# Last stage: the first image's residual added in PSUM by a matmul with a scaled identity, and later residuals loaded in the middle of an image

## The edit

For image 0 a float32 matmul pair with 256 times the identity adds the residual to `ps_w`, and ScalarE writes the finished first layer straight into `xr[0]`; VectorE then only takes the statistics. The tiles `add` and the add on VectorE stay for images 1 to 3. SyncE issues the residual loads of images 2 and 3 at step 8 of images 0 and 1; before, they stood after the third piece of image 0 was placed and after the last step of image 1.

```diff
@@ -1404,6 +1404,7 @@
             PIECES = 8
             ZR = H // PIECES
             norm = tile(ctx, "norm", [P, ZR * W], F32)
+            scaled = tile(ctx, "scaled", [P, P], F32)
             zs_hi = [tile(ctx, f"zs_hi{i}", [P, ZR, WP], F16) for i in range(2)]
             zs_lo = [tile(ctx, f"zs_lo{i}", [P, ZR, WP], F16) for i in range(2)]
             stats = tile(ctx, "stats2", [P, GROUPS, 6], F32)
@@ -1420,6 +1421,7 @@
 
             f_d = [sem(f"depthwise_loaded{i}") for i in range(2)]
             f_zero = sem("finish_borders_zeroed")
+            f_scaled = sem("scaled_identity_written")
             BORDERS = 2 + 4
             f_dhi = sem("depthwise_hi_split")
             f_dlo = sem("depthwise_lo_split")
@@ -1516,7 +1518,6 @@
                 load_x(1)
                 for k in range(3):
                     place(0, k)
-                load_x(2)
                 for b in range(B):
                     for n in range(GROUPS):
                         if (now := beside(b, n)) and n % 3 < 2:
@@ -1525,8 +1526,8 @@
                             place(*now)
                         if b or n:
                             store(GROUPS * b + n - 1)
-                    if b == 1:
-                        load_x(3)
+                        if n == 8 and b < 2:
+                            load_x(b + 2)
                 store(B * GROUPS - 1)
                 for k in range(3):
                     sp.wait_ge(f_st[k], 16 * B * GROUPS // 3)
@@ -1559,7 +1560,14 @@
                     s = slice(k * GN, (k + 1) * GN)
                     for i, (w, d) in enumerate(((wpw_hi, d_hi), (wpw_hi, d_lo), (wpw_lo, d_hi))):
                         for half in halves:
-                            mm = pe.matmul(ps_w[j % 2][half, 0:GN], w[:, half], d[e][:, s], start=(i == 0), stop=(i == 2))
+                            mm = pe.matmul(ps_w[j % 2][half, 0:GN], w[:, half], d[e][:, s], start=(i == 0),
+                                           stop=(i == 2 and p > 0))
+                    if p == 0:
+                        rows_ = xr[0][:].rearrange("p (r o) -> p r o", r=H // BR)[:, :, (6 * q + j) * W:(6 * q + j + 1) * W]
+                        for half in halves:
+                            mm = pe.matmul(ps_w[j % 2][half, 0:GN].rearrange("p (k r g) -> p r g k", k=PH, r=H // BR),
+                                           scaled[:, half], rows_.rearrange("p r (g k) -> p r g k", k=PH),
+                                           start=False, stop=True)
                     mm.then_inc(f_pw, 1)
 
                 def moments(p):
@@ -1595,6 +1603,8 @@
                             mm = pe.matmul(ps_c[m % 3][half, 0:GN], w[:, half], y[m % 2][:], start=(i == 0), stop=(i == 2))
                     mm.then_inc(f_cv, 1)
 
+                pe.wait_ge(f_x[0], 16)
+                pe.wait_ge(f_scaled, 1)
                 for q in range(TQ):
                     for j in range(6):
                         pointwise(0, q, j)
@@ -1622,8 +1632,14 @@
                 def pointwise_out(p, q, j):
                     n = GROUPS * p + 6 * q + j
                     act.wait_ge(f_pw, n + 1)
-                    if past(n - 1):
-                        act.wait_ge(f_x1, n - 1)
+                    if p == 0:
+                        rows_ = xr[0][:].rearrange("p (r o) -> p r o", r=H // BR)[:, :, (6 * q + j) * W:(6 * q + j + 1) * W]
+                        act.activation(rows_.rearrange("p r (g k) -> p r g k", k=PH),
+                                       ps_w[j % 2][:, 0:GN].rearrange("p (k r g) -> p r g k", k=PH, r=H // BR),
+                                       ACT.Identity, bias=vec(BPW), scale=UNSCALE).then_inc(f_add, 1)
+                        return
+                    if n > GROUPS + 1:
+                        act.wait_ge(f_x1, n - 1 - GROUPS)
                     act.activation(add[j % 2][:].rearrange("p (r g k) -> p r g k", r=H // BR, k=PH),
                                    ps_w[j % 2][:, 0:GN].rearrange("p (k r g) -> p r g k", k=PH, r=H // BR),
                                    ACT.Identity, bias=vec(BPW), scale=UNSCALE).then_inc(f_add, 1)
@@ -1709,9 +1725,15 @@
                         return rows_[:, :, q * (6 * W) + j * W:q * (6 * W) + (j + 1) * W]
 
                     def taken(j):
-                        dve.wait_ge(f_x1, GROUPS * p + 6 * q + j + 1)
+                        if p:
+                            dve.wait_ge(f_x1, GROUPS * (p - 1) + 6 * q + j + 1)
                         dve.bn_stats(stats[:, q * 6 + j, :], x1(j)).then_inc(f_bn, 1)
 
+                    if p == 0:
+                        for j in groups:
+                            dve.wait_ge(f_add, 6 * q + j + 1)
+                            taken(j)
+                        return
                     for j in groups:
                         dve.wait_ge(f_add, GROUPS * p + 6 * q + j + 1)
                         dve.tensor_tensor(x1(j), x1(j), add[j % 2][:].rearrange("p (r w) -> p r w", w=W),
@@ -1774,7 +1796,7 @@
                     dve.tensor_tensor(zs_lo[n % 2][:, :, 1:1 + W], norm[:].rearrange("p (h w) -> p h w", h=ZR),
                                       zs_hi[n % 2][:, :, 1:1 + W], ALU.subtract).then_inc(f_zlo, 1)
 
-                dve.wait_ge(f_x[0], 16)
+                dve.tensor_scalar(scaled[:], ident[:], WSCALE, None, ALU.mult).then_inc(f_scaled, 1)
                 for q in range(TQ):
                     first_layer(0, q, range(6))
                 moments(0)
```

## The computation

```python
x = x + _L0(_gn(x))     # ... out = _conv(out, w_dw, 3, groups=C); out = _bn(out, ..); out = _conv(out, w_pw, 0)
x = x + _L1(_gn(x))     # x1, x2 = halves of the channels
# y_res  = depthwise 3x3 of x1 with kernels made from mean(x1)
# y_stat = conv 3x3 of x2 with w_static
# einsum('nchw,oc->nohw', concat(y_res, y_stat), w_fuse) + b_fuse
def _gn(v, G=32):       # mean and variance over a group of 4 channels and all pixels of an image
    ...
```

## Baseline

| what | before |
|---|---|
| span of the profiled execution | 2721.6 us |
| TensorE, VectorE, ScalarE, GpSimd busy in the whole span | 89%, 79%, 59%, 34% |
| pointwise part of image 0 (first depthwise load to last statistics) | 2257.6 to 2302.0 us |
| first matmul of `ps_y` in the last stage | 2315.1 us |
| load of a residual image, 4608 KB, issue to landing (median of 3) | 16.1 us |
| load of a depthwise eighth, 576 KB | 4.4 us |
| store of a step's output, 192 KB | 2.6 us |
| placing of a piece in `z`, 147 KB a transfer | 2.9 us |

### One profiled run, no edit

One profiled execution on the slowest core, in us unless ns is written; L12 is line 12 of the kernel. 1 busy time (PEld: TensorE's weight loads), 2 busy tenths in 40 slices (PEclk: granted clock), 3 DMA queues, 4 the chain that ended last, 5 costly groups with the idle time before them and its releaser, 6 DMA issues. The chain is left out here.

```text
span 2721.6 us, 77448 instructions
## 1 busy us (share of the span) xinstructions
PE 2418.3 (89%) x31302; PEld 1465.3 (54%) x31302; DVE 2142.0 (79%) x3864; ACT 1599.1 (59%) x3015; POOL 918.4 (34%) x906
## 2 busy tenths in 40 slices
PE   0289999999999999999999999958898893899899
PEld 0145555555555555555555555535555551566576
DVE  4768888888888888888888888858888866678683
ACT  1147777677777677777777777634444543455453
POOL 1224444444444444444444444442222212000000
PEclk9989999999999999999999999979999996899899
DMA  7134444444444444444444444467777746754742
GB/s 254 73 73 117 117 117 116 115 114 117 112 116 115 115 115 115 115 115 116 114 116 117 117 117 117 109 142 177 199 190 189 196 132 222 204 142 131 214 117 85
DMA packets 277604, 366.88 MB, mean 135 GB/s; under 512 B 178401, under 2 KB 229569, under 8 KB 275713
## 3 DMA queue, kind: packets, MB, share of 16 engines
q1 hardware_dynamic: 272688, 359.43, 50.7%
q10 hardware_dynamic: 4560, 2.50, 0.4%
HBM read 141.22 MB, written 78.64 MB: 81 GB/s over the span
## 5 line engine op out<-in xcount | busy, mean ns | idle before, releaser
L952 POOL TENSOR_TENSOR p_lo<-p,p_hi 128x512 f16<-128x512 f32 x576 | 681.4, 1183 | 886.6 <-ACT p_hi L871 729.4
L870 ACT ACTIVATE p<-ps 128x512 f32<-128x512 f32 x576 | 344.0, 597 | 130.2 <-PE ps L749 125.6
L1027 DVE TENSOR_REDUCE mx<-ps 128x8 f32<-128x512 f32 x576 | 388.5, 689 | 17.2 <-PE ps L718 8.4
L871 ACT ACTIVATE p_hi<-ps 128x512 f16<-128x512 f32 x576 | 340.6, 591 | 0.0
L1584 PE MATMUL ps_y<-z,wd_hi 128*64 128x384 f16 x864 | 286.1, 332 | 11.6 <-DMA z<-zs_lo 11.6
L655 PE MATMUL ps_l<-slab_hi,wl_hi 128*128 128x384 f16 x864 | 287.8, 333 | 0.0
L657 PE MATMUL ps_l<-slab_hi,wl_lo 128*128 128x384 f16 x864 | 287.0, 332 | 0.0
L656 PE MATMUL ps_l<-slab_lo,wl_hi 128*128 128x384 f16 x864 | 286.8, 332 | 0.0
L1584 PE MATMUL ps_y<-z,ws_hi 128*64 128x384 f16 x864 | 286.3, 332 | 0.0
L1584 PE MATMUL ps_y<-z,wd_lo 128*64 128x384 f16 x864 | 285.9, 331 | 0.0
L1584 PE MATMUL ps_y<-z,ws_lo 128*64 128x384 f16 x864 | 285.7, 331 | 0.0
(11 more groups left out here) (197 smaller groups left out, 6258.3 us busy)
## 6 DMA issues: line engine op xcount, KB each, us to landing
qblk<-qblk SPq DMA_DIRECT2D x192, 384.0 KB, 5.3
local_d<-loc SPq DMA_DIRECT2D x48, 416.0 KB, 4.9
attn_d<-o_t SPq DMA_DIRECT2D x48, 416.0 KB, 5.7
o_in<-attn_d SPq DMA_DIRECT2D x128, 156.0 KB, 4.3
l_in<-local_d SPq DMA_DIRECT2D x128, 156.0 KB, 3.9
x_rows<-in_x SPq DMA_DIRECT2D x39, 480.0 KB, 6.2
xb<-in_x SPq DMA_DIRECT2D x8, 2304.0 KB, 17.5
kz_hi<-k_hi SPq DMA_DIRECT2D x192, 96.0 KB, 2.5
```

Of the source, the lines that this page charges most:

```text
L870: act.activation(p32[w % SLOTS][:], ps_2[w % 2][:], ACT.Exp)
L871: act.activation(p_hi[w % SLOTS][:], ps_2[w % 2][:], ACT.Exp).then_inc(s_exp, 1)
L952: pool.tensor_tensor(p_lo[w % SLOTS][:], p32[w % SLOTS][:], p_hi[w % SLOTS][:], ALU.subtract).then_inc(s_plo, 1)
L1027: dve.tensor_reduce(mx[:, w * HALF:(w + 1) * HALF], ps_1[w % 2][:].rearrange("p (h j) -> p h j", h=HALF), AX.X, ALU.max).then_inc(s_max, 1)
```

## Timing with the edit

The edit saved 0.54% of the run time.

The changed kernel takes 2709.4 us (median of 4 runs, 2707.58 to 2712.62), the kernel before 2724.41 us beside it: a ratio of 0.9946, with a 95% interval of 0.9928 to 0.9963. So it is faster by 0.54%, some 15 us. The profiled execution took 2709.89 us, its span is 2707.2 us.

What follows compares the result with a forecast made beforehand. Placements beside residual loads were taken to limit image starts, and VectorE's add and statistics image 0's pointwise part, with TensorE bounding it afterwards. 2723.2 - 12.8 - 9.8 + 3 + 4 = 2707.6 us; predicted 2707, range 2697 to 2720.

Steps and rivals of the forecast that it cites:

- What the residual load of image 3 costs at the start of image 2: Start of image 2, last stage: marks 110.80 us apart with the load, 98.05 without, so moving it saves 12.8 us.
- What the residual load of image 2 costs at the start of image 0: Start of image 0, last stage: a placement takes 12.66 us against a 2.9 us median, so moving the load saves 9.8 us.
- What the loads cost in their new place: Step 8 of images 0 and 1: depthwise loads queued behind 16 us of residual come late, +1.5 us each, +3 us.
- What bounds image 0's pointwise part: Image 0's pointwise part: the bound moves from VectorE to TensorE, +1 us for each of four quarters, +4 us.
- The strongest way to the other side: Last stage: clock stays at 1.2 GHz, +21 us over four quarters, late depthwise loads +6, about 2728 us; slower got 0.05.
- Its smaller part: Last stage, within the case for about 2728 us: late depthwise loads add 6 us.

## Review

### Why the prediction was right, and which of its terms were not

The forecast was 2707 us, with a range of 2697 to 2720 us, and faster; 2709.4 us was measured (ratio 0.9946, 0.9928 to 0.9963). The direction and the place of the gain were right. Two smaller terms were wrong by 7.8 and 4.8 us, with opposite signs, and nearly made up for each other: that the forecast came within 3 us is luck to that extent.

The main cause is that two residual loads of 4.6 MB no longer stand beside the placements that TensorE waits for at an image's start. With the loads moved alone, and the residual still added by VectorE, the kernel took 2712.3 us against 2723.7 us (0.9956, 0.9941 to 0.9971); with the matmul alone it took 2722.5 us (0.9993, 0.9983 to 1.0002), which is no measurable gain.

The lengths below are of the last stage, which takes each image in 24 steps of 4 rows; the pointwise part of the next image runs beside steps 6 to 17.

- **What the residual load of image 3 costs at the start of image 2.** The forecast took 12.8 us from the distance of two equal points in images with and without the load. Measured: the part ahead of step 6 of image 2 fell from 60.7 to 48.2 us, 12.5 us. Right. The distance between equal points of two images holds all that the collision costs, with the slower matmuls behind the wait.
- **What the residual load of image 2 costs at the start of image 0.** The forecast took 9.8 us, the long placement less a usual one. Measured: from the first convolution to step 6 of image 0 the time fell from 37.2 to 25.9 us, 11.3 us. Right in kind and 1.5 us too low. The term priced the placement alone; behind the wait the convolutions took 5.24 us at a granted clock of 0.56, where such a group takes 2.95 us at 1.00. That these 2.3 us are what was missing is argued and not tested.
- **What the loads cost in their new place.** The forecast allowed 1.5 us for each of two; measured were 5.8 and 5.0 us in steps 6 to 17, 10.8 us in place of 3. The mechanism was named (a depthwise load behind 16 us of residual, against three steps of slack), its size was not worked out. The depthwise load that usually takes 4.4 us took 14.84 and 14.20 us. Three steps of about 4.4 us are 13 us, but its split by ScalarE (1.17 us) and the subtraction on VectorE (1.37 us) must be done in them too. TensorE then waited 4.0 us for it in image 0 and 3.4 us in image 1, and after the wait its matmuls cost some 1.7 and 1.6 us more, at a granted clock of 0.69 and 0.68. The forecast had neither the second term nor a difference worked out for the first. With the loads issued at step 14 instead of 8 these steps took 50.3 us in each image and the kernel 2698.1 us, though loads and stores behind the residual load were as late, which shows that this load was the loss.
- **What bounds image 0's pointwise part.** The forecast moved the bound from VectorE to TensorE and charged 4 us. Measured: the time from the first depthwise load to the first convolution fell by 0.8 us (57.5 to 56.7), and 56.9 us with the matmul alone. The step that failed is that TensorE becomes the bound. It was priced with a clock between the two levels, starting from the granted 0.67 (that denser work might lift the clock was named and given no weight), and with 6.4 us of f16 work for a quarter, which was the busy time in 10 us and not in a quarter of 9.2 us. With the f32 pairs the granted clock was 1.00 (2.4 GHz) from 2270 to 2300 us, with the matmul alone too, where it was 0.50 to 0.67 before and 0.53 to 0.78 with the loads moved alone. A group of six f16 and two f32 matmuls then took 1.13 us, so the six groups of a quarter need 6.8 us. (The 9.3 of 10 us that the profile shows as busy overstate this, as matmuls overlap and their ends are modelled.) A quarter took 8.1 and 7.8 us, and before 9.2 us: a load of 4.42 us, a split of 1.17 us and a subtraction on GpSimd of 2.38 us follow each other before the buffer is free again. TensorE waited for this subtraction, 0.65 us at a time. The pointwise part itself became 1.8 us shorter (44.4 to 42.6 us); the first placement in `z` behind it took 6.44 in place of 5.47 us, which took 1.0 us of that back.
- **The strongest way to the other side** (a clock that stays at 1.2 GHz, 21 us more) did not happen, as the point before shows. Its smaller part, late depthwise loads at 6 us, was exceeded, with the 10.8 us above.

The sum of the forecast was -12.8 - 9.8 + 3 + 4 = -15.6 us; the same terms measured are -12.5 - 11.3 + 10.8 - 0.8 = -13.8 us, and the last stage as a whole fell by 14.3 us, the kernel by 15.0 us.

### What to carry to other kernels

Where a large load goes in a stream of smaller ones is decided by what is issued just behind it. In this kernel it paid to put it where, for its full length, nobody needs another transfer soon: compare the slack of each transfer issued behind it, loads and stores alike (the time until its buffer is used, less the work that has to be done on it first), with the large load's whole landing time. Add what TensorE loses to a lower clock after the wait, some 1.6 us for a wait of 3.4 to 4 us here. Moving two such loads from an image's start to its middle gained 24 us and gave 11 back; six steps later, behind the last depthwise load that is read in the same image, they gave nothing back. Issuing them from another engine's queue did not help, 2709.1 against 2709.4 us.

Work taken from a busy engine brings only what the next loop leaves over: VectorE went from 9.27 to about 4.3 us busy in 10, and the part became 1.8 us shorter, of 44.4 us.

### What was not expected of the hardware

Issuing can be slow too. With the residual load under way, one store's issue held SyncE for 8.66 us in the changed kernel (0.33 us is usual), and the next depthwise load went out right behind it, some 10 us after the one before; nobody waited for that one. With the residual load on ScalarE's queue such an issue was still 8.24 us. Why an issue is held so long is not shown. The timeline of SyncE in the changed kernel:

```profile
2350.73 0.43 SPq L1478 DMA_DIRECT2D xr<-in_x  x1
2353.52 0.38 SPq L1483 DMA_DIRECT2D d_in<-dw_d  x1
2354.77 8.66 SPq L1510 DMA_DIRECT2D out<-o_sb  x1
2363.48 0.44 SPq L1483 DMA_DIRECT2D d_in<-dw_d  x1
```

VectorE's busy time before the change was partly waiting. In the kernel before, the add of line L1717 takes 0.54 us, but 2.35 us when a subtraction of GpSimd is running; VectorE first, then GpSimd at the same time:

```profile
2280.75 2.35 DVE L1717 TENSOR_TENSOR xr<-xr,add 128x384 f32<-128x384 f32 x1 [0.36 <-ACT add L1627]
2283.02 0.55 DVE L1713 BATCH_NORM_STATS2 stats<-xr 128x6 f32<-128x384 f32 x1
2283.49 0.54 DVE L1717 TENSOR_TENSOR xr<-xr,add 128x384 f32<-128x384 f32 x1
```

```profile
2280.32 2.36 POOL L1543 TENSOR_TENSOR d_lo<-d_in,d_hi 128x1152 f16<-128x1152 f32 x1 [2.22 <-ACT d_hi L1620]
```

The subtraction ends at 2282.68 us, and the add 0.42 us later. In the changed kernel a statistics instruction that starts under such a subtraction (2273.68 us, GpSimd from 2273.25 to 2275.62 us) takes its usual 0.56 us. The Trainium skill, page "SBUF — State Buffer", section "Who interferes with whom", says that a VectorE instruction with two SBUF inputs contends with a GpSimd instruction that reads SBUF, and one with at most one SBUF input, outside the two-port modes, doesn't; these rows agree. Two adds in each quarter of 9.2 us meet a subtraction: one held 1.8 us that were no work, and the other, by the 2.35 us that a pair of adds takes there, some 1.3 us. So the busy share of 9.27 in 10 overstated VectorE's work, by some 3 us in a quarter.
